# Attention scores from two float32r parts instead of three bf16 parts

### Which function is being tuned?

```python
q = (normed @ wq.T + bq).reshape(B, L, NH, HD)
k = (normed @ wk.T + bk).reshape(B, L, NH, HD)
v = (normed @ wv.T + bv).reshape(B, L, NH, HD)
scores = jnp.einsum('blhd,bmhd->bhlm', q, k) / math.sqrt(HD)
scores = jnp.where(key_padding_mask[:, None, None, :], -jnp.inf, scores)
attn = jax.nn.softmax(scores, axis=-1)
attn_out = jnp.einsum('bhlm,bmhd->blhd', attn, v).reshape(B, L, D)
x = x + attn_out @ wo.T + bo
# then: adaptive layer norm, MLP of width 1024 with gelu, and the graph attention layer
```

### Which lines change?

q and k are cut into two float32r parts (high by ScalarE, rest by VectorE). Three slots of 16 rows replace six, and a slot takes every eighth partition (partitions 0, 8, ... for slot 0, 4, 12, ... for slot 1, 1, 9, ... for slot 2); the other rows are zero in one operand, the mask row is 6 and the maxima rows are 126 and 127, so that products contract over 126 or 128 rows. QS, KS, the mask row and the parts of the maxima have four bytes an element. The VectorE casts and the GpSimd subtractions for middle and low parts are gone. QS and KS are set up by larger memsets and one ScalarE activation. The room comes from overlays: half of PT lies in `cw`, `xn2` in `attn`, `vT` in `attnT`, `o2` in `OT`; `sf` has its own buffer and no longer shares that of the k rest, and a VectorE wait on `acc_done` ahead of the k rest is gone. The mask row's DMA into KS is issued after the stack copies instead of before.

```diff
-Q_SLOTS = (0, 1, 2, 0, 0, 1)
-K_SLOTS = (0, 0, 0, 1, 2, 1)
+Q_SLOTS = (0, 1, 0)
+K_SLOTS = (0, 0, 1)
 NSLOT = len(Q_SLOTS)
-ROW_MASK = NSLOT * HD
-ROW_MAX = ROW_MASK + 1
-SCORE_K = ROW_MASK + 1
-SHIFT_K = ROW_MAX + 2
+STEP = P // HD
+SLOT_ROW = (0, 4, 1)
+HALF = P // 2
+ROW_MASK = 6
+ROW_MAX = P - 2
+SCORE_K = ROW_MAX
...
         mcol_u8 = sb("mcol_u8", [P, B * NT], U8)
-        mrow = sb("mrow", [B, L], BF16)
+        mrow = sb("mrow", [B, L])
         keep = sb("keep", [P, B, NT])
...
         nT = hi("nT_hi", nT_lo_part)
-        qp = sb("qp", [P, 3, ND, L], BF16)
-        kp = sb("kp", [P, 3, ND, L], BF16)
-
-        qrest = sb("qrest", [P, ND, L])
-        krest = sb("krest", [P, ND, L])
-        QS = sb("QS", [P, NH, L], BF16)
-        KS = sb("KS", [P, NH, L], BF16)
+        qp = sb("qp", [P, 2, ND, L], F32R)
+        kp = sb("kp", [P, 2, ND, L], F32R)
+        QS = sb("QS", [P, NH, L], F32R)
+        KS = sb("KS", [P, NH, L], F32R)
         VS = sb("VS", [P, NT, NH, VW])
         mx = sb("mx", [P, NT, NH])
-        mxp = sb("mxp", [NH // 2, NMAX, 2, L], BF16)
-        PT = sb("PT", [P, PT_HEADS, NT, L])
+        mxp = sb("mxp", [NH // 2, 2, 2, L], F32R)
+        PT_early = cw.rearrange("p k c -> p (k c)")[:, 0:PT_HEADS // 2 * NT * L].rearrange(
+            "p (n t q) -> p n t q", n=PT_HEADS // 2, t=NT)
+        PT_late = sb("PT_late", [P, PT_HEADS // 2, NT, L])[:]
+        PT = [part[:, n] for part in (PT_early, PT_late) for n in range(PT_HEADS // 2)]
         OT = sb("OT", [P, NH // 4, L])
...
         rstd2 = sb("rstd2", [P, NT])
-        xn2 = sb("xn2", [P, NT, D])
+        xn2 = attn
         nT2 = hi("nT2_hi", nT2_lo_part)
...
         nz = sb("nz", [P, NT])
-        vT = [sb("vT_" + part, [P, ND, L], F32R)[:] for part in ("hi", "lo")]
-        sf = krest
+        vT = attnT
+        sf = sb("sf", [P, NT, D])
         sfT = [sb("sfT_" + part, [P, ND, L], F32R)[:] for part in ("hi", "lo")]
...
         rden2 = sb("rden2", [P, U, NH])
-        o2 = sb("o2", [P, U, D])
+        o2 = OT
         acc = sb("acc", [P, NT, D])
-        mask_scr = nc.dram_tensor("mask_scratch", [B, L], BF16, kind="Internal").ap()
+        mask_scr = nc.dram_tensor("mask_scratch", [B, L], F32, kind="Internal").ap()
         quest_scr = nc.dram_tensor("quest_scratch", [B, D], F32, kind="Internal").ap()
...
         rest_done = sem("rest_done")
-        mid_done = sem("mid_done")
-        low_q, low_k = sem("low_q"), sem("low_k")
+        zeros_done = sem("zeros_done")
         v_done = sem("v_done")
...
                     sp.dma_start(gw[:], gat_w[:, :, 3 * D:8 * D]).then_inc(w_gat, 16)
-                    sp.wait_ge(setup_pool, 4)
+                    sp.wait_ge(setup_pool, 5)
                     sp.dma_start(mask_scr, mrow[:]).then_inc(mask_out, 16)
...
                         if part == r:
-                            sp.dma_start(dst[at * HD:(at + 1) * HD],
-                                         parts[:, r]).then_inc(sent, 16)
+                            sp.dma_start(dst[SLOT_ROW[at]:P:STEP].bitcast(F32),
+                                         parts[:, r].bitcast(F32)).then_inc(sent, 16)
...
                     for r in range(2):
-                        sp.dma_start(QS[ROW_MAX + r:ROW_MAX + r + 1, first:end, :],
-                                     mxp[0:end - first, g, r]).then_inc(m_stack[g], 16)
-
-                if a is not None:
+                        sp.dma_start(QS[ROW_MAX + r:ROW_MAX + r + 1, first:end, :].bitcast(F32),
+                                     mxp[0:end - first, g % 2, r].bitcast(F32)).then_inc(m_stack[g], 16)
+
+                if a is not None:
+                    if b is None:
+                        sp.wait_ge(zeros_done, 1)
+                        sp.wait_ge(setup_pool, 4)
+                    else:
+                        sp.wait_ge(st_psum, NH * a)
+                    stack(QS, Q_SLOTS, qp, 0, (hi_done, 2 * ND * a + ND), q_stack)
+                    stack(QS, Q_SLOTS, qp, 1, (rest_done, 2 * ND * a + ND), q_stack)
+                    stack(KS, K_SLOTS, kp, 0, (hi_done, 2 * ND * (a + 1)), k_stack)
+                    stack(KS, K_SLOTS, kp, 1, (rest_done, 2 * ND * (a + 1)), k_stack)
                     if b is None:
                         sp.wait_ge(mask_out, 16)
-                    else:
-                        sp.wait_ge(st_psum, NH * a)
-                    sp.dma_start(KS[ROW_MASK:ROW_MASK + 1, :, :],
+                    sp.dma_start(KS[ROW_MASK:ROW_MASK + 1, :, :].bitcast(F32),
                                  mask_scr[bass.ds(a, 1)].rearrange("o (x q) -> o x q", x=1).to_broadcast([1, NH, L])
                                  ).then_inc(k_stack, 16)
-                    stack(QS, Q_SLOTS, qp, 0, (hi_done, 2 * ND * a + ND), q_stack)
-                    stack(QS, Q_SLOTS, qp, 1, (mid_done, 2 * a + 1), q_stack)
-                    stack(QS, Q_SLOTS, qp, 2, (low_q, a + 1), q_stack)
-                    stack(KS, K_SLOTS, kp, 0, (hi_done, 2 * ND * (a + 1)), k_stack)
-                    stack(KS, K_SLOTS, kp, 1, (mid_done, 2 * (a + 1)), k_stack)
-                    stack(KS, K_SLOTS, kp, 2, (low_k, a + 1), k_stack)
                     if b is None:
...
             pool.wait_ge(setup_pool, 1)
-            nc.gpsimd.memset(QS[ROW_MASK:P], 1.0).then_inc(setup_pool, 1)
+            nc.gpsimd.memset(QS[0:HALF].bitcast(F32), 1.0).then_inc(setup_pool, 1)
...
-                pool.wait_ge(rstd1_done, 1)
-                nc.gpsimd.memset(KS[ROW_MASK:P], -1.0).then_inc(setup_pool, 1)
+                pool.wait_ge(ln1, 5)
+                nc.gpsimd.memset(KS[HALF:P].bitcast(F32), -1.0).then_inc(setup_pool, 1)
+                nc.gpsimd.memset(KS[0:HALF].bitcast(F32), 0.0).then_inc(setup_pool, 1)
                 pool.wait_ge(w_mask, 32)
-                pool.wait_ge(setup_pool, 3)
+                pool.wait_ge(setup_pool, 4)
                 nc.gpsimd.tensor_scalar(mrow[:], mrow_u8[:], MASKED, None, ALU.mult).then_inc(setup_pool, 1)
-                pool.wait_ge(setup_pool, 4)
+                pool.wait_ge(setup_pool, 5)
...
                 nc.gpsimd.tensor_tensor(bout, bout, row[:, R_BOUT1], ALU.add).then_inc(setup_pool, 1)
-                pool.wait_ge(setup_pool, 7 + ND2 * NC)
+                pool.wait_ge(setup_pool, 8 + ND2 * NC)
                 nc.gpsimd.tensor_tensor(bout, bout, row[:, R_BSELF], ALU.add).then_inc(setup_pool, 1)
-                pool.wait_ge(setup_pool, 8 + ND2 * NC)
+                pool.wait_ge(setup_pool, 9 + ND2 * NC)
...
                                             ALU.mult).then_inc(adjw_done, 1)
-                if h is not None and a is not None:
-
-                    pool.wait_ge(mid_done, 2 * h + 1)
-                    pool.wait_ge(q_stack, 16 * NSLOT * h)
-                    nc.gpsimd.tensor_tensor(qp[:, 2], qrest[:], qp[:, 1], ALU.subtract).then_inc(low_q, 1)
                 if b is not None:
...
                     nc.gpsimd.tensor_tensor(rstd2[:], rstd2[:], minus_half[:], ALU.pow).then_inc(rstd2_done, 1)
-                if h is not None and a is not None:
-                    pool.wait_ge(mid_done, 2 * h + 2)
-                    pool.wait_ge(k_stack, 16 * (NSLOT + 1) * h)
-                    nc.gpsimd.tensor_tensor(kp[:, 2], krest[:], kp[:, 1], ALU.subtract).then_inc(low_k, 1)
                 if b is not None:
...
                     act.wait_ge(mxT_psum, NMAX * a + g + 1)
-                    act.wait_ge(m_stack[g], 32 * a)
-                    nc.scalar.activation(mxp[0:end - first, g, 0], MAX_BK[g][0:end - first, 0:L],
+                    if g < 2:
+                        act.wait_ge(m_stack[(2, 1)[g]], 32 * a)
+                    else:
+                        act.wait_ge(m_stack[0], 32 * (a + 1))
+                    nc.scalar.activation(mxp[0:end - first, g % 2, 0], MAX_BK[g][0:end - first, 0:L],
                                          ACT.Copy).then_inc(mx_hi, 1)
...
                     table(0, ACT.Copy)
+                    nc.scalar.activation(QS[HALF:P].rearrange("p h q -> p (h q)"),
+                                         ident[HALF:P, 0:1].to_broadcast([HALF, NH * L]), ACT.Copy,
+                                         scale=0.0).then_inc(zeros_done, 1)
                     act.wait_ge(w_qkv, 16)
...
                         act.wait_ge(o_psum, 4 * a if n < PT_HEADS else 4 * a + (n - PT_HEADS) // 4 + 1)
-                    nc.scalar.activation(PT[:, n % PT_HEADS].rearrange("p t q -> p (t q)"), ST_BK[n % 2][:], ACT.Exp,
+                    nc.scalar.activation(PT[n % PT_HEADS].rearrange("p t q -> p (t q)"), ST_BK[n % 2][:], ACT.Exp,
                                          scale=SCALE).then_inc(exp_done, 1)
...
-                def rest(n, parts, rest, c):
+                def rest(n, parts, c):
...
                         return
-                    dve.wait_ge(low_q, h)
-                    dve.wait_ge(low_k, h)
                     dve.wait_ge(hi_done, 2 * ND * h + ND * (n + 1))
```

(44 more changed lines are left out.)

### Where does the old version spend its time?

One profiled execution on the slowest core, in us unless ns is written; L12 is line 12 of the kernel. 1 busy time (PEld: TensorE's weight loads), 2 busy tenths in 40 slices (PEclk: granted clock), 3 DMA queues, 4 the chain that ended last, 5 costly groups with the idle time before them and its releaser, 6 DMA issues.

```text
span 454.5 us, 10579 instructions
## 1 busy us (share of the span) xinstructions
PE 408.1 (90%) x3684; PEld 348.8 (77%) x3684; DVE 372.3 (82%) x793; ACT 240.1 (53%) x474; POOL 181.0 (40%) x193
## 2 busy tenths in 40 slices
PE   3818999999999999999999999999999998989995
PEld 3716689868877788869886888778886987669884
DVE  4737767898998889988998899898988899968464
ACT  2404817375646556474736565656637563647223
POOL 8401123343650547053532456054624352234524
PEclk9958999999999999999999999999999999999998
DMA  7793360017500480029201660039000820010000
GB/s 259 282 134 147 100 120 21 2 49 137 80 1 25 119 99 23 1 54 163 43 1 47 122 68 23 1 116 121 23 1 24 156 58 2 25 53 23 2 1 23
DMA packets 26617, 31.26 MB, mean 69 GB/s; under 512 B 3024, under 2 KB 25056, under 8 KB 26336
## 3 DMA queue, kind: packets, MB, share of 16 engines
q1 hardware_dynamic: 26592, 30.93, 32.1%
HBM read 16.10 MB, written 2.11 MB: 40 GB/s over the span
## 4 chain that ended last, share of the span: by engine, by line
PE 37%; issue 22%; DVE 18%; POOL 12%; DMA 5%; ACT 3%; SPq 2%; POOLq 1%; DVEq 1%
PE bk L1132 8%; PE bk L1017 6%; PE bk L1067 5%; POOL s L473 4%; PE bk L1094 3%; PE bk L1026 3%; PE bk L1166 3%; PE bk L1008 3%; DMA mask_scratch<-mrow 2%; DVE qp L762 2%; DVE mx L742 2%; POOL x L466 2%; DMA KS<-kp 2%; DVE cw L804 2%; SPq L339 1%
## 5 line engine op out<-in xcount | busy, mean ns | idle before, releaser
L742 DVE TENSOR_REDUCE mx<-bk 128x2 f32<-128x512 f32 x128 | 82.5, 681 | 14.7 <-PE bk L1067 14.3
L611 ACT ACTIVATE PT<-bk 128x512 f32<-128x512 f32 x128 | 71.8, 595 | 29.3 <-PE bk L1094 29.0
L1067 PE MATMUL bk<-KS,QS 97*128 97x256 bf16 x256 | 49.5, 281 | 8.8 <-DVE mx L742 5.0
L448 POOL TENSOR_TENSOR adj_i<-adj_i,edge 128x880 f32<-128x880 f32 x8 | 15.3, 1918 | 98.0 <-DVE cnt L779 98.0
L1094 PE MATMUL bk<-QS,KS 99*128 99x256 bf16 x256 | 47.2, 275 | 1.1 <-DMA QS<-mxp 0.6
L473 POOL TENSOR_TENSOR s<-s,mx 128x320 f32<-128x320 f32 x32 | 23.3, 728 | 48.1 <-DVE mx L904 48.1
L428 POOL TENSOR_TENSOR hT_lo_part<-hT_lo_part_f,cw 128x512 fp32r<-128x512 f32 x24 | 31.9, 1331 | 17.4 <-DVE cw L804 17.2
L520 ACT ACTIVATE hT_lo_part_f<-bk,col 128x256 f32<-128x256 f32 x64 | 26.9, 473 | 17.9 <-PE bk L1017 17.2
L1166 PE MATMUL bk<-PT,VS 128*32 128x256 f32 x512 | 32.6, 384 | 0.2 <-ACT PT L611 0.2
L1042 PE MATMUL bk<-qkvw_hi 128*128 128x256 f32 x136 | 25.0, 320 | 7.6 <-DMA QS<-qp 7.6
L1240 PE MATMUL bk<-VB,hT_lo_part_f 128*128 128x68 f32 x256 | 31.3, 271 | 0.0
(11 more groups left out here) (157 smaller groups left out, 1116.5 us busy)
## 6 DMA issues: line engine op xcount, KB each, us to landing
QS<-qp SPq DMA_DIRECT2D x48, 128.0 KB, 4.3
KS<-kp SPq DMA_DIRECT2D x48, 128.0 KB, 4.5
adj_i<-in_adj SPq DMA_DIRECT2D x8, 440.0 KB, 3.2
xt<-in_x SPq DMA_DIRECT2D x8, 256.0 KB, 3.1
x<-in_x SPq DMA_DIRECT2D x8, 256.0 KB, 2.7
out<-acc SPq DMA_DIRECT2D x8, 256.0 KB, 2.2
ow_lo_f<-in_ow_w SPq DMA_DIRECT2D x1, 1280.0 KB, 10.5
gw<-in_gat_w SPq DMA_DIRECT2D x1, 1280.0 KB, 13.1
```

Of the source, the lines that this page charges most:

```text
L611: nc.scalar.activation(PT[:, n % PT_HEADS].rearrange("p t q -> p (t q)"), ST_BK[n % 2][:], ACT.Exp, scale=SCALE).then_inc(exp_done, 1)
L742: nc.vector.tensor_reduce(mx[:, t, n:n + 2], S_BK[j % 2][:].rearrange("p (h q) -> p h q", h=2), AX_X, ALU.max).then_inc(max_done, 1)
L1067: last = mm(S_BK[j % 2][:, i * L:(i + 1) * L], QS[0:SCORE_K, n + i, t * P:(t + 1) * P], KS[0:SCORE_K, n + i, :], start=True, stop=True)
```

### What were the times without the change?

| what | value |
|---|---|
| median time | 457.47 us |
| profiled execution | 456.29 us, span 454.5 us, granted clock 0.981 |
| TensorE (PE) busy over the span | 408.1 us, 90% |
| VectorE (DVE) busy over the span | 372.3 us, 82% |
| ScalarE (ACT), GpSimd (POOL) busy | 240.1 us, 181.0 us |
| one steady batch, 199.6 to 249.4 us: PE, DVE, ACT, POOL busy | 47.24, 44.78, 28.92, 21.47 of 49.80 us, granted clock 1.00 |
| first 34.5 us: PE busy | 16.00 us |

### Faster or slower?

New time over old: 0.9899, so faster.

The changed kernel takes 452.79 us (452.13 to 453.66), the kernel before 457.41 us: a ratio of 0.9899 (0.9878 to 0.9921), 4.6 us less, where 12 us less was forecast. The profiled execution has a span of 450.4 us against 454.5.

A forecast was written before the change was run, and what follows sets the result against it. TensorE was taken as the tightest engine, waiting for VectorE, with at most some 2.5 us a batch to gain. From 457.5 us, 7 us at the start and 5 us over seven batches gave 445.5 us, range 438 to 453.

The forecast's parts named there:

- the start: Before the first scores: six copies, no middle and low parts and the mask row last save about 7 of 9 us.
- the gain of a steady batch: In each steady batch: 1.2 us of waits recovered less 0.5 us for float32r, net 0.7 us, about 5 us over seven.
- the recovered waits: TensorE's waits in a steady batch: fewer VectorE casts and GpSimd subtractions win back 1.2 us a batch.
- the price of the type: Score products in float32r: 0.12 against 0.11 us each, 64 a batch, put at 0.5 us a batch.
- The bound: Steady batch: TensorE busy 47.24 of 49.80 us, waiting 2.56 us, nearly all for VectorE; gain at most some 2.5 us.
- the cast of q: One of two VectorE casts a batch to be removed, 1.47 us long, counted towards TensorE's recovered waits.
- the strongest way to the other side: Score products: unhidden weight loads make float32r cost 0.16 us, not 0.12; 26 us more, about 471 us; slower had chance 0.08.
- KS whole at 25 us: At the start: the stacked score operand KS should be complete at about 25 us, although the memsets grow.

### Why was the prediction only half right?

The direction was right, and the sum was too large: 12 us less was forecast, 7 us at the start and 0.7 us in each of seven batches, and 4.6 us were measured (457.41 to 452.79 us). The step that failed is the gain of a steady batch: 0.7 us less was forecast and 0.1 us more was measured, because the recovered waits were put too high and the price of the type too low. The start came out 1.2 us below its 7 us, for another reason than the one given.

**The main cause.** The 4.6 us come from the start of the program alone, and there from where the copied rows land. A copy that stacks a part of q or k for the scores writes 16 rows of SBUF. With the rows eight partitions apart it lands in about 4 us (median of the run; 5 to 6 us at the start), and the first score products begin at 28.72 us. With the same changed kernel and each slot in 16 adjacent partitions it lands in about 7 us (7 to 11 us at the start), they begin at 33.56 us, and the kernel takes 457.21 us beside 456.99 us of the kernel before. Everything else in the change nearly cancels: in the steady batch, less VectorE and GpSimd work is worth 0.74 us and the dearer score products cost 0.90 us. The batch takes 49.90 us after, 49.80 us before.

**The bound was right.** TensorE is the tightest engine in the steady batch, and its waits were for VectorE, so a batch had no more than 2.56 us to gain. With the third part taken out and bf16 products kept, 5.6 us of the whole time went, 0.74 us in one steady batch and 0.65 us on the mean of five.

**The recovered waits were too large: 1.2 us forecast, 0.74 us measured.** I saw rightly that in the kernel before GpSimd's subtraction for the low part of k slows the two normalisations beside it (1.49 us with it, 0.74 us without) and that TensorE would wait less for them; their stage shortened by 0.56 us. But the cast of q, 1.47 us of VectorE's time, gave nothing, because TensorE did not wait for it: with the third part taken out and bf16 products kept, the stage of the shifted products took 16.51 us as before, with 1.8 us less VectorE work in it. Of the 2.56 us of waits a batch only 0.8 us went in the changed kernel.

**The price of the type was too small: 0.5 us forecast, 0.90 us measured.** I took 0.12 against 0.11 us a product from a stretch where the weight loads are hidden, and charged it 64 times (that is 0.64 us, where I wrote 0.5). It holds wherever a run's first weight load starts early. But in many runs that load starts only just before the products ahead of it end, after a wait for VectorE or behind products with 32-column weights, and there its length shows: it takes 188 ns in float32r and 98 ns in bf16. Each such run paid about 0.12 us at its entry (a pair 0.45 instead of 0.33 us, four products 0.67 instead of 0.54 us). Six such runs in the stage of the shifted products account for its 0.66 us. The kernel before with the type alone changed took 464.63 us beside 456.87 us, and the changed kernel with bf16 products 445.72 us. I had named the weight load that is no longer hidden as the strongest way to the other side, with 0.05 us on every product, 26 us more, and 471 us in the end. The mechanism was the right one, but it is paid once a run: the whole price of the type was 7.8 us.

**The start was near in size by luck and wrong in its reason: 7 us forecast, 5.8 us measured at the first scores.** I gave it to six copies instead of twelve, to the middle and low parts that went, and to the mask row going last. In the changed kernel with adjacent rows all of that is still there, and the first scores gained only 0.96 us. The layout, which the forecast never priced, is worth the other 4.84 us. With the mask row first the kernel took 452.05 us and the scores began at 28.58 us, so the order is worth nothing that is seen. With twelve copies of 8 rows they began 1.86 us later, at 30.58 us, but these copies also left the DMA engines half idle, so the price of their number alone stays open. The first scores also move from one kernel to the next where the copies are the same or nearly so: 34.52, 34.94 and 35.09 us in three kernels with the copies of before, 28.72 and 29.98 us in two with those of the change. So the 0.96 and 1.86 us are rough, and the 4.84 us are clear of it. The forecast had KS whole at 25 us, as if copies landed soon after they are issued. But the DMA engines were still full with weights and earlier copies, and the last copy took 7.3 us.

**Of the lead at the start, 4.1 us reached the end.** The first batch took back 0.5 us and the six after it 1.1 us, some 0.2 us each (over five of them the batch was 49.92 us long against 49.74 us). The forecast allowed that part of the lead could be lost, but it had the batches gain 5 us.

### What carries over to other kernels?

Price a change of operand type at the places where the products stand, not from a dense stretch: look in the timeline how long before the end of the products ahead each run's first weight load starts, and count the runs where it starts late. When a copy writes few partitions, look at which ones: 16 rows spread over the partitions landed in about 4 us and 16 adjacent ones in about 7 us, at the same bytes and packets. That matters where somebody waits for the copy, here at the start; in the steady batches it changed nothing (49.89 against 49.90 us). Where two effects of one change meet on the tightest engine, take each alone before summing them; here they were 0.74 and 0.90 us a batch with opposite signs, and the difference is nothing like either of them.

### What did the runs show of the hardware that I had not expected?

- Copies into 16 adjacent partitions ran at 121 to 125 GB/s, with 1 KB packets (before) and with 2 KB packets (adjacent slots) alike; with the rows eight partitions apart they ran at 206 GB/s. In both the DMA engines are shown busy all through, so the busy share at one time does not tell a slow destination from a fast one. Copies of 8 rows, eight partitions apart, showed the engines half busy and ran at 149 GB/s.
- A float32r weight load of 128 columns took 188 ns, a bf16 one 98 ns, the same with 99 rows as with 128. Where the load starts 0.27 us before the products ahead end, the difference is almost invisible (0.12 against 0.11 us a product); where it starts 0.06 or 0.07 us before, it is about 0.12 us once a run.
- With the copies issued 2.7 us later the first scores began no later (28.58 against 28.72 us). For most of those 2.7 us the DMA engines of the changed kernel were full with weights.
- Two VectorE normalisations took 1.49 us beside a GpSimd subtraction and 0.73 us in the one batch of the same kernel where none ran.
